# Attention with group norm: scores and maxima in two row groups of 64, values in bursts of four blocks

**Trace summary.** The page is one execution under the profiler, slowest core; times in us unless marked ns, Lnnn a source line. Parts: engine busy times, 40 slices in busy tenths (PEclk is TensorE's granted clock), DMA queues, the critical chain, the costliest instruction groups (busy, mean ns, idle before and its releaser), DMA issues. The chain is left out here.

```text
span 195.3 us, 4875 instructions; the slowest of 8 cores (192.5 to 195.3 us)
## 1 busy us (share of the span) xinstructions
PE 176.9 (91%) x1836; PEld 93.9 (48%) x1836; DVE 147.0 (75%) x350; ACT 131.6 (67%) x215; POOL 129.7 (66%) x139
## 2 busy tenths in 40 slices
PE   0059998999899999999999999999999999999993
PEld 0056442564465455545456555554444455545651
DVE  3469587457767778779878879898899897976354
ACT  2039475485776878788788778889889799564310
POOL 7000029994257929692969599799899899999100
PEclk9999999699999999999999999999999999999999
DMA  5992004432020101020101010100010000000025
GB/s 136 264 337 69 0 0 119 139 95 75 5 60 15 51 16 48 7 59 21 43 25 37 24 42 4 38 26 5 26 35 4 0 5 0 4 0 3 0 109 215
DMA packets 6655, 10.55 MB, mean 54 GB/s; under 512 B 1512, under 2 KB 2664, under 8 KB 6632
## 3 DMA queue, kind: packets, MB, share of 16 engines
q1 hardware_dynamic: 6632, 10.25, 17.9%
HBM read 3.93 MB, written 1.57 MB: 28 GB/s over the span
## 5 line engine op out<-in xcount | busy, mean ns | idle before, releaser
L1106 POOL TENSOR_TENSOR p_lo<-p_f 128x512 f16<-128x512 f32 x71 | 89.0, 1263 | 26.9 <-ACT p_f L717 26.6
L717 ACT ACTIVATE p_f<-score_ps 128x1024 f32<-128x1024 f32 x64 | 65.3, 1021 | 4.1 <-PE score_ps L565 4.1
L884 DVE CUSTOM_DVE_ANT_0 pair_max<-sm_ps,excess 128x512 bf16<-128x512 f32 x64 | 44.1, 689 | 12.2 <-ACT excess L740 11.0
L740 ACT ACTIVATE excess<-sm_ps 128x512 f32<-128x512 f32 x64 | 38.3, 598 | 19.2 <-PE sm_ps L528 17.8
L898 DVE TENSOR_TENSOR p_lo<-p_f 128x512 f16<-128x512 f32 x57 | 47.2, 831 | 1.3 <-ACT p_f L717 1.3
L581 PEld LDWEIGHTS o_ps<-v_sb,p_f 128*128 128x128 bf16 x512 | 37.3, 97 | 15.6 <-issue 9.3
L581 PE MATMUL o_ps<-v_sb,p_f 128*128 128x97 f16 x512 | 44.4, 205 | 0.0
L583 PE MATMUL o_ps<-v_sb,p_lo 128*128 128x49 f16 x512 | 42.7, 185 | 0.0
L565 PE MATMUL score_ps<-qk,kx 48*128 48x512 f16 x128 | 39.0, 382 | 0.0
L559 PE MATMUL score_ps<-qx,kx 112*128 112x512 f16 (+1 forms) x128 | 38.1, 379 | 0.0
L583 PEld LDWEIGHTS o_ps<-v_sb,p_lo 128*128 128x128 f16 x512 | 37.1, 96 | 0.8
(11 more groups left out here) (146 smaller groups left out, 276.0 us busy)
## 6 DMA issues: line engine op xcount, KB each, us to landing
p_f<-w_qkv_t SPq DMA_DIRECT2D x3, 576.0 KB, 9.6
x_res<-x SPq DMA_DIRECT2D x6, 256.0 KB, 6.0
out<-x_res SPq DMA_DIRECT2D x6, 256.0 KB, 2.1
qk<-qk SPq DMA_DIRECT2D x12, 96.0 KB, 2.3
qx<-qk SPq DMA_DIRECT2D x11, 96.0 KB, 2.2
kx<-qk SPq DMA_DIRECT2D x11, 96.0 KB, 2.3
wp_st<-w_proj_t SPq DMA_DIRECT2D x1, 576.0 KB, 11.4
qx<-qk SPq DMA_DIRECT2D x5, 64.0 KB, 2.0
```

What stands on the lines that cost most here:

```text
L717: nc.scalar.activation(p_f[:, r:r + 2, :].rearrange("p r n -> p (r n)"), score_all[:, b * HALF:(b + 2) * HALF], ACT.Exp, scale=SCALE)\
L740: nc.scalar.activation(excess[:, k % 2, :], sm_ps[0][:], ACT.Relu).then_inc(excess_ready, 1)
L884: nc.vector.tensor_tensor_reduce(pair_max[:, k % 2, :], sm_ps[1][:], excess[:, k % 2, :], 1.0, LEAST, ALU.add, ALU.max, max_row[:, n % 2, ...
L1106: nc.gpsimd.tensor_tensor(p_lo[:, r, :], p_f[:, r, :], p_hi[:, r, :], ALU.subtract).then_inc(plo_pool, 1)
```

**Old kernel.**

| | before |
|---|---|
| median of 3 runs | 197.13 us (196.88 to 198.82) |
| profiled execution, span | 195.3 us (cores 192.5 to 195.3) |
| PE busy | 176.9 us, 91% |
| DVE busy | 147.0 us, 75% |
| ACT busy | 131.6 us, 67% |
| POOL busy | 129.7 us, 66% |
| first and last exp pair (L717) start | 45.3 and 177.1 us |

**Task.**

```python
def reference(x, w_qkv, w_proj, b_proj):          # x: (8, 384, 32, 32), N = 1024 tokens an image
    h = group_norm(x, groups=32, eps=1e-5)
    q, k, v = split(tokens(h) @ w_qkv.T)          # 8 heads of 48 channels
    attn = softmax(einsum('bhnd,bhmd->bhnm', q, k) * 48 ** -0.5)
    out = einsum('bhnm,bhmd->bhnd', attn, v)
    return x + (out @ w_proj.T + b_proj)
```

**Modification.** Every head has four tiles (high and low queries, high and low keys), each holding the same 48 channels twice, in rows 0 to 47 and in rows 64 to 111, in a ring of six heads. Even blocks use the lower copy and odd blocks the upper one, for three products of 49, 48 and 48 rows, and the issue order alternates between the groups; the two products of the maxima are in the lower and in the upper group, at the beginning and the end of a period. The values follow in bursts of four blocks in every second period. The maxima are taken of every fourth query, so that the four numbers in a partition are neighbours in the row, and go by DMA from max_neg straight into both copies of the row. The turns on TensorE, VectorE's copies and the warm-up products before the first turn are gone. The memsets of GpSimd are six of a whole tile at the start, in place of two for each head and one. Some slots of the projections of v and q/k and of the output's turns move.

```diff
     FIRST = NT + 6
-    LAG = 6
+    BURST = 4
+    LAG = BURST + 2
+    SLOWEST = NT + LAG - BURST
     DRAIN = 5
+    HEAD_RING = 6
     PRING = 8
     RING = 2
     SCORES = 4
 
     UP = 64
     KD = UP + D
-    SHIFT_ROW = [UP + 32] + [D] * (HEADS - 1)
-    FIRST_SHIFT = SHIFT_ROW[0]
     VW = 2 * D + 2
...
-    WARM_TURN = 9
...
-    TURN_PERIODS = (39, 43, 63, 64)
-    AUX += [(2 * period, "turn", i) for i, period in enumerate(TURN_PERIODS)]
+    TURN_SLOTS = (80, 88, 124, 128)
+    AUX += [(slot, "turn", i) for i, slot in enumerate(TURN_SLOTS)]
...
-        g -= LAG + NT - 2 + 2 * delay
+        g -= SLOWEST + 2 * delay
...
-        qx = [sb(f"qx{u}", [P, N], F16) for u in range(HEADS)]
-        kx = [sb(f"kx{u}", [P, N], F16) for u in range(HEADS)]
-
-        qk2 = [sb(f"qk2_{u}", [P, N], F16) for u in range(HEADS)]
+        qh = [sb(f"qh{r}", [P, N], F16) for r in range(HEAD_RING)]
+        kh = [sb(f"kh{r}", [P, N], F16) for r in range(HEAD_RING)]
+        ql = [sb(f"ql{r}", [P, N], F16) for r in range(HEAD_RING)]
...
             def assemble_q(u):
                 unit = NH * 2 * max(t for t, *_ in head_pieces(u, 0)) + NH - 1
-                sp.wait_ge(const_done, rows_ready(u))
+                head_is_free(u)
                 sp.wait_ge(aux_free, AUX_NUMBER["qk", unit] + 1)
-                for tile, p0, n, r in head_pieces(u, 0):
-                    sp.dma_start(qx[u][r:r + n, :], qk[p0:p0 + n, 0, tile, :]).then_inc(asm_done[u], 16)
-                    sp.dma_start(qk2[u][r:r + n, :], qk[p0:p0 + n, 1, tile, :]).then_inc(asm_done[u], 16)
-                for tile, p0, n, r in upper_pieces(u, 0):
-                    sp.dma_start(qx[u][r:r + n, :], qk[p0:p0 + n, 0, tile, :]).then_inc(asm_done[u], 16)
+                for copy in (0, UP):
+                    for tile, p0, n, r in head_pieces(u, 0):
+                        for part, heads in enumerate((qh, ql)):
+                            sp.dma_start(heads[u % HEAD_RING][copy + r:copy + r + n, :], qk[p0:p0 + n, part, tile, :]).then_inc(asm_done[u], 16)
 
             def assemble_k(u):
                 unit = NH * (2 * max(t for t, *_ in head_pieces(u, 0)) + 1) + NH - 1
+                head_is_free(u)
+                sp.wait_ge(const_done, CONSTS)
                 sp.wait_ge(aux_free, AUX_NUMBER["qk", unit] + 1)
-                for tile, p0, n, r in head_pieces(u, CT):
-                    sp.dma_start(qk2[u][UP + r:UP + r + n, :], qk[p0:p0 + n, 0, tile, :]).then_inc(asm_done[u], 16)
-                    sp.dma_start(kx[u][r:r + n, :], qk[p0:p0 + n, 0, tile, :]).then_inc(asm_done[u], 16)
-                for tile, p0, n, r in upper_pieces(u, CT):
-                    sp.dma_start(kx[u][r:r + n, :], qk[p0:p0 + n, 1, tile, :]).then_inc(asm_done[u], 16)
+                for copy in (0, UP):
+                    for tile, p0, n, r in head_pieces(u, CT):
+                        for part, heads in enumerate((kh, kl)):
+                            sp.dma_start(heads[u % HEAD_RING][copy + r:copy + r + n, :], qk[p0:p0 + n, part, tile, :]).then_inc(asm_done[u], 16)
 
             def row(n):
                 u, half = divmod(n, NH)
-                sp.wait_ge(row_ready, n)
-                r = SHIFT_ROW[u]
-                sp.dma_start(qx[u][r:r + 1, tokens(half)].rearrange("a (t p) -> a t p", p=P), max_t[:, n % 2, :]).then_inc(row_done, 16)
+                sp.wait_ge(max_ready, n + 1)
+                if u >= HEAD_RING:
+                    sp.wait_ge(score_full, HS * (u - HEAD_RING + 1))
+                for copy in (0, UP):
+                    sp.dma_start(qh[u % HEAD_RING][copy + D:copy + D + 1, tokens(half)].rearrange("a (p t) -> a p t", t=QT), max_neg[:, n % 2, :])\
+                        .then_inc(row_done, 16)
 
             for piece in range(CT * NH):
                 t, c = piece // NH, tokens(piece % NH)
...
             for u in range(2):
                 assemble_q(u)
                 assemble_k(u)
+            row(0)
...
-            def max_chunk(c):
-
-                u, i = divmod(c, HS)
-                nt, second = divmod(i, 2)
-                if i == 0:
+            def maxima(k, second):
+
+                u, nt = divmod(k, NT)
+                if nt == 0 and not second:
                     if u == 0:
                         pe.wait_ge(aux_high_ready, FIRST_KEYS)
                     else:
                         pe.wait_ge(asm_done[u], 16 * HEAD_DMAS[u])
                     pe.wait_ge(kdiff_ready, u + 1)
-                if c >= RING:
-                    pe.wait_ge(sm_free if second else excess_ready, c // 2)
-                n = c // NT - 1
-                if c % NT == 2 and n > 0:
-                    pe.wait_ge(row_ready, n)
-                q, k = max_operands(u)
-                diff = k_diff[0:D, u % 2, :] if u == 0 else k_diff[UP:KD, u % 2, :]
-                nc.tensor.matmul(sm_ps[second][:], q[:, nt * P:(nt + 1) * P], k[:, tokens(1)] if second else diff,
+                if k > 0:
+                    pe.wait_ge(sm_free if second else excess_ready, k)
+                q, keys = max_operands(u, second)
+                half, t = divmod(nt, QT)
+                nc.tensor.matmul(sm_ps[second][:], q[:, half * HALF + t:(half + 1) * HALF:QT], keys[:, tokens(1)] if second else k_diff[0:D, u % 2, :],
                                  start=True, stop=True).then_inc(sm_full, 1)
 
-            def first_row_turn():
-                keep_warm(WARM_TURN)
-                pe.wait_ge(max_ready, 1)
-                for q in range(QT):
-                    mm = nc.tensor.matmul(first_row[:, q * P:(q + 1) * P], first_neg[:, q, :], ident[:], start=True, stop=True)
-                mm.then_inc(first_turned, 1)
-
-            def row_turn(n):
-
-                pe.wait_ge(excess_ready, min((NT * (n + 1)) // 2 + 1, STEPS // 2))
-                pe.wait_ge(max_ready, n + 1)
-                nc.tensor.matmul(sm_ps[0][0:QT, 0:P], max_neg[:, n % 2, :], ident[:], start=True, stop=True).then_inc(row_turned, 1)
-
-            def open_scores(g):
-
+            def score_operands(g):
                 u, i = divmod(g, HS)
                 half, mt = divmod(i, NT)
-                if g == 0:
-                    pe.wait_ge(const_done, CONSTS)
-                    pe.wait_ge(asm_done[0], 16 * HEAD_DMAS[0])
-                    pe.wait_ge(first_row_ready, 1)
-                elif mt == 0:
-                    pe.wait_ge(row_done, 16 * (g // NT))
+                copy = g % 2 * UP
+                return u % HEAD_RING, slice(copy, copy + D), slice(copy, copy + D + 1), slice(mt * P, mt * P + P), tokens(half)
+
+            def open_scores(g):
+
+                u, i = divmod(g, HS)
+                half, mt = divmod(i, NT)
+                if i // 2 == 0:
+                    pe.wait_ge(asm_done[u], 16 * HEAD_DMAS[u])
+                if mt // 2 == 0:
+                    pe.wait_ge(row_done, 2 * 16 * (g // NT + 1))
                 if g < SCORES:
                     pe.wait_ge(aux_free, max(n + 1 for n in range(LAST_OTHER + 1) if BANK_OF[n] == ("score", g)))
                 if g >= SCORES:
                     pe.wait_ge(p_ready, (g - SCORES) // 2 + 1)
-                rows = KD + 1 if SHIFT_ROW[u] > UP else KD
-                nc.tensor.matmul(score_ps[g % SCORES], kx[u][0:rows, mt * P:mt * P + P], qx[u][0:rows, tokens(half)], start=True, stop=False)
-
-            def close_scores(g):
-
-                u, i = divmod(g, HS)
-                half, mt = divmod(i, NT)
-                nc.tensor.matmul(score_ps[g % SCORES], kx[u][0:D, mt * P:mt * P + P], qk2[u][0:D, tokens(half)], start=False, stop=True)\
-                    .then_inc(score_full, 1)
+                r, _, rows, m, n = score_operands(g)
+                nc.tensor.matmul(score_ps[g % SCORES], kh[r][rows, m], qh[r][rows, n], start=True, stop=False)
+
+            def key_lows(g):
+
+                r, rows, _, m, n = score_operands(g)
+                nc.tensor.matmul(score_ps[g % SCORES], kl[r][rows, m], qh[r][rows, n], start=False, stop=False)
+
+            def query_lows(g):
+
+                r, rows, _, m, n = score_operands(g)
+                nc.tensor.matmul(score_ps[g % SCORES], kh[r][rows, m], ql[r][rows, n], start=False, stop=True).then_inc(score_full, 1)
 
             def values(g):
...
+                if 0 <= s < STEPS:
+                    maxima(s // 2, 0)
                 if g >= 0:
+                    open_scores(g + 1)
                     open_scores(g)
-                    open_scores(g + 1)
-
-                for half in range(2):
-                    if g >= 0:
-                        close_scores(g + half)
-                    if 0 <= s < STEPS:
-                        max_chunk(s + half)
-                if s == NT:
-                    first_row_turn()
+                    key_lows(g + 1)
+                    key_lows(g)
+                    query_lows(g + 1)
+                    query_lows(g)
+                if 0 <= s < STEPS:
```

(108 more changed lines are left out.)

**Effect.** Slower: a run takes 0.75% more time than it did.

The kernel after takes 198.88 us at the median of 20 runs (197.45 to 201.21), the kernel before 197.15 us (195.16 to 199.73, 20 runs). The ratio is 1.0075, with a 95% interval of 1.0043 to 1.0107: slower by 0.75%, 1.5 us, where 192.6 us was forecast. In 9 of the 20 executions of after, the profiled one among them, one core has a mean clock of 0.957 or less (17 us at half clock in the profile), and as the ratio compares fast executions alone and leaves eight of these nine out, the 199 us of the profile are not the 0.75%.

A forecast was written before the change was run, and what follows sets the result against it. TensorE was taken to set the pace first, GpSimd later. Layout changes (6.4 us) and turns of the maxima (3 us at most) free about 9 us; roughly half counts: 197.1 - 4.5 = 192.6 us, range 188.5 to 198.5.

The forecast's parts named there:

- the four turns of a period stay: TensorE, each period: six products still take four turns of about 0.22 us, so no matmul time is saved there.
- 0.20 us for two periods leave: TensorE, layout changes: once per burst, every second period, saves 0.20 us per two periods, 6.4 us in all.
- 9 us leave TensorE and half of them, 4.5 us, are gained up to 120 us: TensorE: layout changes and turns of the maxima save about 9 us; roughly half counts, before GpSimd is nearly full.
- the scores start no earlier: Start of the kernel: the turn of the first row goes but its DMA comes, so no gain was counted.
- The way to the slower side: Bursts: late GpSimd subtractions and ScalarE's waiting copy lose 0.4 us net per half of the heads, 203 us; slower 0.18.
- a third of the loss: Same waits in the bursts, with only a third of that loss: the kernel takes 199 us.
- the class within 1%: Whole kernel: time after within 1% of the time before, chance 0.19.

**Why the prediction was wrong.**

**The main cause: the bursts of four blocks.** With nothing but the bursts put back to two blocks the ratio to before went from 1.0075 (1.0043 to 1.0107) to 0.9922 (0.9859 to 0.9984), 3.0 us. Cores at full clock went from 192.6 to 190.6 us, which is 2.0 us of it; the rest falls to the slowest of the eight cores, which in after was one with a clock dip. Without the bursts the rest of the change is a gain of 0.8%; with them it is a loss of 0.75%.

**That the four turns of a period stay, in pairs of row groups: right.** Pairs start together, 0.22 to 0.23 us apart. TensorE's busy time on a core at full clock fell from 174.1 to 170.6 us.

**That 0.20 us for two periods leave when the layout changes once per burst, 6.4 us in all: this step failed.** The changes cost what was read: in the kernel with bursts of two the last pair starts at 146.00 us and the values at 146.30, 0.08 us more than a turn, and a period takes 1.64 us with two changes. Yet this kernel, with twice the changes, is the faster one. The Trainium skill says on the page "TensorEngine Tiling (Array Packing)", section "Key Properties", that changing the tiling mode drains TensorE; the gaps of 0.08 to 0.11 us here agree. But a burst splits the work of two periods into 0.9 us and about 2.2 us on TensorE, while ScalarE, working without a pause, took 1.40 us from exp to exp. With one bank for each of the maxima's products TensorE does not run ahead in the short period, and in the long one ScalarE waits for it: the weight loads waited 20 us at the maxima (3.8 us with bursts of two), and two periods took 3.52 us in place of the 3.06 us that the sum assumed (3.26 us before, less 0.20) and of 3.28 us with bursts of two. The step took the saving from TensorE's own sum and set nothing against it in these periods; what decides is whether the others' results are there at the moment when an uneven order asks for them. That the bursts cost the time is shown by the run without them. How their cost is shared among the waits at the maxima, ScalarE's copy of the values, which waited 8.5 us (2.1 us before), and the wait for GpSimd near the end was not measured apart, and no run gave the maxima a second bank. The Trainium skill says on the same page, section "PSUM Bottleneck", that tiling speeds up TensorE but not the emptying of PSUM; the waits here are of that kind, for the relu and the maximum that empty two banks.

**That 9 us leave TensorE and half of them, 4.5 us, are gained up to 120 us: not so.** The exps of after began 1.1 us ahead of those of before, and the exp that starts at 120.09 us before starts at 120.24 us after: nothing had been gained where GpSimd was said to leave room. On cores at full clock the first to the last exp took 131.8 us before and 132.5 us after. With bursts of two it took 130.5 us: 1.3 us less than before. There the turns of the maxima on TensorE and the copies of VectorE have gone, and all scores are in pairs; how these share the gain was not measured apart.

**That the scores start no earlier, since the first row's turn goes but its DMA comes: a small miss.** The first exp came 1.1 us earlier (42.4 to 41.3 us). The row's DMA held up the first scores little: the weight loads waited for such a DMA once, for at most 0.4 us, on the cores of after without a dip.

**The way to the slower side was seen in part.** The prediction named GpSimd's late subtractions in the second half of a burst and ScalarE's copy waiting for the whole burst, with 203 us, or 199 us at a third of the loss. That the measured 198.9 us stands beside the 199 is luck: the third was not worked out from anything. The measured 0.75% lies in the class within 1%, which had 0.19. Of the two waits, ScalarE's copy did wait longer, and GpSimd's came once and late: TensorE stood idle for 1.46 us at 170 us on a full-clock core until GpSimd's subtraction was done. The waits for relu and maximum, 20 us against the 2.2 us at the maxima before, were left out of the prediction.

**The clock was left out altogether.** The time is that of the slowest of eight cores, and this one usually has a dip to half clock (1.2 GHz). Two places of after bring dips. One is the start: TensorE is idle for 0.72 and 0.50 us at about 32 us, and on the cores with a dip the clock falls 0.5 to 1.8 us after the second. Filling this idle time with 27 small products into a free bank took the start dips away in both kernels. It brought after from 1.0075 to 1.0021, the slowest core from 196.0 to 194.8 us, and before to 0.9896, the slowest core from 195.2 to 193.9 us: the start dip costs before as much, so it does not set the two apart. (The dips are longer in after: in 7 of its 12 compared executions a core has a mean clock of 0.974 or less, in the 17 of before none is under 0.979. Why is open.) The other place is new: a dip of 3 us at 172 to 181 us. Core 3 of after, with the granted clock in the third column from the end:

```profile
170.00:173.00 3.00, 1.39 (x36) 1.21 (x36) 1.25 (x2) 1.75 (x3) 3.00 (x3) 1.00 0.00 0
173.00:177.00 4.00, 4.00 (x32) 1.90 (x32) 2.52 (x5) 2.37 (x3) 3.88 (x5) 0.57 0.01 4
177.00:180.00 3.00, 3.00 (x38) 1.82 (x37) 0.40 (x1) 0.35 (x1) 2.27 (x3) 1.00 0.00 0
```

It follows the 1.4 to 1.6 us in which TensorE waits there for GpSimd. It stood on 8 of 24 cores in the three profiles with bursts of four and the maxima's products in their place (23 of the 24 have the idle time), and on none of 32 in the four profiles of before, of before with the filling and of bursts of two with and without it. Filled alike, after was at 1.0021 and before at 0.9896, although the full-clock cores of after were no slower than those of before (192.7 and 193.3 us); the slowest core was one with a dip in all ten executions of the filled after and in none of the four of the filled before. That the tail dip, and not something else, makes up this rest is an inference from which cores are slowest; no run took the tail dip away and left the bursts.

**What to carry to other kernels.**

Grouping work to save switches on one engine makes its pace uneven: work out the short period and the long one each for itself, and compare the short one with what the engines that empty its buffers need, not the mean. Take care with the order of products that fill a single buffer: with the lower product of the maxima moved behind the scores, and its reader waiting for both, the kernel took 216.5 us in place of 198.9 us. On eight cores read the clock of every core before the rows of the slowest one: the slowest core's rows show a dip, a full-clock core's rows show the kernel.

**What the runs showed of the hardware.**

- Dips of very different length follow the same idle time. On TensorE of after, core 1, stretches of time with their length, the busy time of TensorE, its weight loads, VectorE, ScalarE and GpSimd, then the granted clock, the DMA share and GB/s:

```profile
28.00:34.00 6.00, 4.78 (x25) 1.90 (x24) 4.09 (x9) 2.95 (x5) 5.83 (x8) 1.00 0.53 148
34.00:38.00 4.00, 4.00 (x19) 1.90 (x18) 2.28 (x7) 2.31 (x7) 3.90 (x4) 0.53 0.43 128
38.00:44.00 6.00, 6.00 (x30) 3.58 (x29) 2.81 (x8) 2.87 (x9) 0.00 (x0) 0.50 0.36 87
44.00:51.00 7.00, 6.47 (x23) 2.86 (x22) 2.73 (x9) 1.94 (x3) 1.04 (x1) 0.50 0.46 123
51.00:54.00 3.00, 3.00 (x17) 1.10 (x16) 1.22 (x2) 1.95 (x3) 0.00 (x0) 0.95 0.03 0
```

  The clock stayed at half for 17 us here, for 10 us on core 4 and for 3 to 4 us on core 6, with the same program and TensorE busy nearly throughout. Why it came back late on some cores is open; with nine more products in period 8 one core still had a dip of 7 us.
- 27 products of 128x128 into a free bank, placed where TensorE was idle for 0.73 and 0.52 us, gained 1% on the kernel before of 197 us (0.9896). Without them some core had a mean clock under 0.996 in 15 of 17 compared executions, with them in none of four.
- The same idle time does not bring a dip on every core: idle times of 1.4 to 1.6 us near 170 us on 23 cores were followed by a dip on 8 of them.
